# Natural scores taken ahead of the image tokens' softmax, and two feeds moved into cross-attention's drain

## The chip, the cores and the metric

The kernel runs on one core of a Trainium2 chip. The metric is the device time of one execution in microseconds (us), lower is better. Five engines work side by side, each through its own list of instructions in order: TensorE (PE in the profile; PEld is its weight loads), VectorE (DVE), ScalarE (ACT), GpSimd (POOL) and SyncE (SP, which here only starts transfers). They meet at semaphores alone: an instruction may wait until a counter that another engine raises has reached a number.

## The reference

Two stages over x of 4 batches, 512 rows, 160 columns, with a context of 77 tokens. The first is a cross-attention with 20 heads of width 8, in which the last 4 context tokens (image tokens) have a softmax of their own; the second is a transformer block: self-attention and cross-attention (20 heads of width 64) and a gated feed-forward, each behind a layer norm.

```python
def _L0_xattn_ref(hidden_states, encoder_hidden_states, spatial_mask, W_q, W_k, W_v, W_k_ip, W_v_ip, W_out, b_out):
    # HEADS = 20, head width Dh = 8, NUM_TOKENS = 4, SEM_SCALE = 0.5
    ...
    text_ehs = encoder_hidden_states[:, :-NUM_TOKENS]        # 73 text tokens
    ip_ehs = encoder_hidden_states[:, -NUM_TOKENS:]          # 4 image tokens
    q = heads(hidden_states @ W_q)
    k_t = heads(text_ehs @ W_k); v_t = heads(text_ehs @ W_v)
    scores_t = jnp.einsum('bhsd,bhtd->bhst', q, k_t) * attn_scale
    probs_t = jax.nn.softmax(scores_t, axis=-1)
    text_out = jnp.einsum('bhst,bhtd->bhsd', probs_t, v_t)
    ...
    k_ip = heads(ip_ehs @ W_k_ip); v_ip = heads(ip_ehs @ W_v_ip)
    attn_scores = jnp.einsum('bhsd,bhnd->bhsn', q, k_ip) * attn_scale
    qsem = _l2norm(jnp.einsum('bhst,bte->bhse', probs_t, text_ehs))
    sem = jnp.einsum('bhse,bne->bhsn', qsem, _l2norm(ip_ehs))
    probs_ip = jax.nn.softmax(attn_scores + SEM_SCALE * sem, axis=-1) * spatial_mask[None, None, :, None]
    ip_out = jnp.einsum('bhsn,bhnd->bhsd', probs_ip, v_ip)
    ...
    return (text_out + ip_out) @ W_out + b_out + hidden_states

def _L1_xattn_ref(x, context, ...):                          # HEADS = 20, DHEAD = 64, FF_INNER = 640
    n = _layer_norm(x, ln1_g, ln1_b)
    x = x + _attention(n, n, a1_wq, a1_wk, a1_wv, a1_wo, a1_bo)
    n = _layer_norm(x, ln2_g, ln2_b)
    x = x + _attention(n, context, a2_wq, a2_wk, a2_wv, a2_wo, a2_bo)
    x = _geglu_ff(_layer_norm(x, ln3_g, ln3_b), ff_w1, ff_b1, ff_w2, ff_b2) + x   # a * gelu(gate) @ w2 + b2
    return x

# x (4, 512, 160), ctx_2048 (4, 77, 256), fside_S_0 (512,)
x = _L0_xattn_ref(x, ctx_2048, fside_S_0, ...)
x = _L1_xattn_ref(x, ctx_2048, ...)
```

## The kernel before

All of it is written by hand: one block of code for each engine, in which every instruction stands in the order in which it runs, with its waits written out (`need_at(signal, n)`, `wait_ge`). No scheduler decides anything. Rows are tiled by 128 (RT = 4 row tiles to a batch), and there are 8 banks of 128 x 512 floats that TensorE writes (`bank[0]` to `bank[7]`).

**First attention.** The functions `first_slot(b, u)` of TensorE, ScalarE and VectorE walk over 4 batches b with 20 slots u each. In a slot of batch b, work for the batch ahead (c = b + 1, where `after` holds) and for the one behind (b - 1, where `past` holds) is mixed in. For the batch ahead, TensorE computes the natural scores, row tile by row tile (`natural_scores(c, i)`, L1607, slots 11, 14, 15, 16), into banks 0 to 3. VectorE takes them (`take_natural(c, i)`): the maximum over the text tokens (L1130) and a copy of the image tokens' scores to `ip_s[c]` (L1131), and then raises `nat0_taken`. Banks 0 to 3 are also where the transposed scores of batch b are made (`scores0(b, j)`, L1554 and L1556), so the last of these, j = 4 in slot 12, waits until the first natural tile is taken. For the batch behind, VectorE runs the image tokens' softmax: `ip_scores(b - 1, 0..4)` (L1084, L1089, L1092, L1094, L1096) in slots 10 to 13 and `ip_probs` after them; L1092 adds the scores in `ip_s[b - 1]` to the semantic term. Before the change `ip_s[2]` lies where `ip_s[0]` lay, so `take_natural(2, 0)` stands behind `ip_scores(0, 2)`. GpSimd meanwhile spreads the next batch's Gram matrix (L587) and splits weights into leading and rest parts (L558 to L569).

**Self-attention** follows (some 265 to 880 us) and is not touched.

**Cross-attention.** `cross_step(g)` runs over 40 head pairs g = 10 b + p, with steps 40 to 42 as a drain. In step g TensorE makes the scores of pair g (L2174), mixes the values of pair g - 3 (L2186), makes the queries of pair g + 1 and turns the probabilities of pair g - 2 (L2195). Between these a pair goes through VectorE (maximum, difference, sum), ScalarE (exp), GpSimd (the product with the inverse sum) and copies on ScalarE and VectorE. From step 39 on there are no new queries or scores to fill TensorE.

**Feed-forward.** `feed(n)`, n = 5 b + f, makes two 128 x 512 products, gate and value, with 4 matmuls each (L1528 to L1531); `gate(n)` is ScalarE's gelu (L918) and `hidden(n)` VectorE's product (L1479). Between the feeds stand output products: for batch 0 the projections of the last cross-attention batch, `project2(3, i)` (L2108), later `ff_out(b - 1, i)` (L2236), and the turning of norm rows for the next batch, `turn_rows` (L1536), which VectorE prepares (`norm_rows`, L991 and L993) and takes away (`norm_columns`, L963 to L970). Here l = 2 B + 1 + b counts the layer norms. Before the change `feed(n)` itself turns the rows behind its matmuls, and the product comes after that. `feed(0)` stands in step 40 of the drain, all others behind step 42.

## Time and profile before

| | us |
|---|---|
| median of 3 runs | 1220.57 (1219.15 to 1221.03) |
| the profiled execution | 1220.49 |
| its span in the trace | 1218.8 |
| PE busy | 1121.5 (92%) |
| DVE busy | 806.9 (66%) |
| ACT busy, POOL busy | 496.5, 496.4 (41% each) |

The span runs from the first to the last instruction; 1.7 us of the execution lie around it. The granted clock is TensorE's, in parts of full speed (2.4 GHz): 1.00 is full, 0.50 is 1.2 GHz.

### The profile page before, as it was taken

The page shows a single profiled execution, that of the slowest core. Times are in us where ns is not written, and L with a number is a line of the kernel's source. Part 1 is how long each engine was busy: PE and PEld are TensorE (multiplying, and loading weights), DVE is VectorE, ACT ScalarE, POOL GpSimd, SP SyncE. Part 2 cuts the span into 40 slices and gives each one's busy share as a digit, 9 for nine tenths or more (in the row PEclk, how much of TensorE's full clock was granted, in tenths as well). Part 3 has the DMA queues.
Part 4 walks back from the last instruction along what each step waited for, and adds up shares of the span by engine and source line. Part 5 has one row for each costly group of instructions (what it writes and reads, how often), then busy time and mean ns, then how long its engine had stood idle before and what let it go on. Part 6 is the DMA issues. An engine that isn't in the chain of part 4 may idle for free.

```text
span 1218.8 us, 18355 instructions
## 1 busy us (share of the span) xinstructions
PE 1121.5 (92%) x7156; PEld 695.1 (57%) x7156; DVE 806.9 (66%) x1561; ACT 496.5 (41%) x724; POOL 496.4 (41%) x288
## 2 busy tenths in 40 slices
PE   7689798898999999999999999998988999998898
PEld 5344444345555655556555565554555677776777
DVE  5464657676776676666776667665338787878583
ACT  2446364444445333443334433444234444344211
POOL 5424463407745444444544656445303423122000
PEclk9699898899999999999999999998998999999999
DMA  6010102000000000000000000001000000000001
GB/s 140 1 44 1 44 1 55 1 1 1 1 1 1 1 1 1 1 23 1 1 1 1 22 1 1 1 20 68 25 1 12 23 1 1 1 1 2 1 12 33
DMA packets 17716, 16.63 MB, mean 14 GB/s; under 512 B 4428, under 2 KB 15072, under 8 KB 17632
## 3 DMA queue, kind: packets, MB, share of 16 engines
q1 hardware_dynamic: 15200, 13.84, 4.3%
q10 hardware_dynamic: 2431, 1.63, 0.5%
q8 instruction: 58, 0.95, 0.3%
q14 instruction: 27, 0.21, 0.1%
HBM read 14.15 MB, written 1.31 MB: 13 GB/s over the span
## 4 chain that ended last, share of the span: by engine, by line
PE 77%; DVE 13%; issue 5%; ACT 3%; DMA 0%; POOL 0%; SPq 0%; POOLq 0%; DVEq 0%; ACTq 0%
PE scores L1935 10%; PE scores L1894 9%; PE scores L1528 5%; PE scores L1570 4%; PE scores L1876 4%; PE scores L2108 4%; PE scores L1898 3%; PE scores L1969 3%; PE scores L1530 3%; PE scores L1529 3%; PE scores L1531 3%; PE scores L2186 3%; PE scores L2174 3%; PE scores L2195 2%; PE scores L1948 2%
## 5 line engine op out<-in xcount | busy, mean ns | idle before, releaser
L1284 DVE TENSOR_REDUCE nmax<-scores 128x2 fp32r<-128x1024 f32 x160 | 195.5, 1222 | 63.8 <-PE scores L1876 63.6
L848 ACT ACTIVATE prob<-scores 128x1024 f32<-128x1024 f32 x108 | 105.5, 1025 | 157.3 <-PE scores L1898 157.3
L635 POOL TENSOR_TENSOR ksum<-prob 128x1024 f32<-128x1024 f32 x27 | 64.8, 2401 | 220.7 <-PE scores L1948 179.5
L687 ACT ACTIVATE attnT<-scores 13x512 f32<-13x512 f32 (+2 forms) x142 | 83.7, 589 | 174.2 <-PE scores L1935 79.6
L659 POOL TENSOR_TENSOR prob<-prob,inv 128x616 f32<-128x616 f32 x40 | 50.7, 1269 | 191.6 <-DVE inv L1445 191.6
L1935 PE MATMUL scores<-prob,vals 128*64 128x512 f32 x432 | 104.6, 605 | 0.0
L848 ACT ACTIVATE probT<-scores 128x1024 f32<-128x1024 f32 x52 | 50.9, 1025 | 79.1 <-PE scores L1898 79.1
L1894 PE MATMUL scores<-q_hi,k_hi 64*128 64x512 f32 x320 | 65.6, 403 | 10.7 <-issue 8.4
L1876 PE MATMUL scores<-k_hi,q_hi 64*128 64x512 f32 x320 | 72.2, 445 | 2.4 <-DVE nmax L1284 1.4
L1898 PE MATMUL scores<-mrow,ones_r 64*128 64x512 f32 x320 | 66.6, 408 | 7.8 <-DVE mrow L1290 7.7
L639 POOL TENSOR_TENSOR ksum<-ksum,prob 128x1024 f32<-128x1024 f32 x27 | 64.3, 2383 | 5.0 <-ACT prob L848 3.0
L687 ACT ACTIVATE heads_room<-scores 128x512 f32<-128x512 f32 x60 | 35.9, 598 | 74.8 <-PE scores L2186 48.7
L642 POOL TENSOR_TENSOR ksum<-ksum,prob 128x1024 f32<-128x1024 f32 x27 | 65.0, 2409 | 2.1
L635 POOL TENSOR_TENSOR ksum<-probT 128x1024 f32<-128x1024 f32 x13 | 31.3, 2404 | 84.3 <-PE scores L1948 84.3
L1894 PE MATMUL scores<-q_lo,k_hi 64*128 64x512 f32 x320 | 64.5, 395 | 0.0
L1894 PE MATMUL scores<-q_hi,k_lo 64*128 64x512 f32 x320 | 64.5, 395 | 0.0
L1043 DVE TENSOR_TENSOR probT<-scores,prob 73x512 f32<-73x512 f32 x60 | 40.9, 681 | 35.0 <-PE scores L1570 26.4
L602 POOL TENSOR_TENSOR q_rn<-n2g,minus_half 128x20 f32<-128x20 f32 (+1 forms) x7 | 53.6, 7659 | 9.2 <-DVE n2g L1073 9.2
L687 ACT ACTIVATE vals<-scores 128x512 f32<-128x512 f32 (+5 forms) x72 | 36.7, 511 | 39.0 <-PE scores L1850 14.3
L1935 PE MATMUL scores<-probT,vals 128*64 128x512 f32 x208 | 51.5, 617 | 0.0
L2174 PE MATMUL scores<-vals,heads_room 64*128 64x77 f32 x640 | 45.1, 280 | 5.5 <-DVE prob L1433 3.0
L1935 PEld LDWEIGHTS scores<-prob,vals 128*64 128x64 f32 x432 | 26.3, 136 | 41.4 <-issue 36.7
(331 smaller groups left out, 2620.5 us busy)
## 6 DMA issues: line engine op xcount, KB each, us to landing
resid<-x ACTq DMA_DIRECT2D x4, 320.0 KB, 5.8
w2v<-L_xattn_a_wv SPq DMA_DIRECT2D x1, 1280.0 KB, 7.2
w2k<-L_xattn_a_wk SPq DMA_DIRECT2D x1, 1280.0 KB, 5.7
out<-attnT SPq DMA_DIRECT2D x4, 320.0 KB, 2.5
wo<-L_xattn_a_wo SPq DMA_DIRECT2D x1, 800.0 KB, 5.1
w2o<-L_xattn_a_wo SPq DMA_DIRECT2D x1, 800.0 KB, 7.2
w_room<-L_xattn_a_wq SPq DMA_DIRECT2D x2, 320.0 KB, 3.2
w_room<-L_xattn_a_wq SPq DMA_DIRECT2D x8, 80.0 KB, 3.0
```

Source lines behind the costliest of these rows:

```text
L635: nc.gpsimd.tensor_tensor(total, a[:, 0:2 * BANK], a[:, 2 * BANK:4 * BANK], ALU.add)\
L639: nc.gpsimd.tensor_tensor(total, total, c[:, 0:2 * BANK], ALU.add).then_inc(ksum_step.up(), 1)
L642: nc.gpsimd.tensor_tensor(total, total, c[:, 2 * BANK:4 * BANK], ALU.add)\
L687: nc.scalar.activation(out, in_, ACT.Copy, scale=scale).then_inc(done.up(), 1)
L848: nc.scalar.activation(ring[(2 * g + c // 2) % 3][:, half:half + 2 * BANK], two, ACT.Exp)\
L1284: nc.vector.tensor_reduce(nmax[:, g % 2, i, 0:D1 + 1:D1], scores[:, 0:2, :], X, ALU.max, negate=True)\
L1528: mm(out, w[0][:, c], n_hi[:, n, :], start=True, stop=False)
L1876: last = mm(bank[h], q_hi[half, g % QK, i * P:(i + 1) * P], k_hi[half, g % QK, :], start=True, stop=True)
L1894: mm(out[h], k[half, g % QK, keys_c], q[half, g % QK, :], start=(n == 0), stop=False)
L1898: last = mm(out[h], ones_r[half, :], mrow[half, :], start=False, stop=True)
L1935: last = mm(bank[6][half, :], vals[:, c, (2 * p + h) * D1:(2 * p + h + 1) * D1], ring[(2 * g + c // 2) % 3][:, at:at + BANK], start=(c == ...
L2174: last = mm(bank[h][:, i * NT:(i + 1) * NT], qcol2[half, g % 2, i * P:(i + 1) * P], kT2[half, p, b * NT:(b + 1) * NT], start=True, stop=True)
```

## The change

In the first attention, VectorE takes the first natural tile in slot 11 ahead of `ip_scores(b - 1, 1)`, and `ip_scores(b - 1, 2)`, the addition, moves to slot 12. For this `ip_s` gets a room of its own for batch 2 (columns of `vals` that are free then), so that its wait goes; the tiles' layout becomes two halves of two row tiles.

At the end of cross-attention, `feed(0)` stands in step 39 (behind the values of pair 36) and `feed(1)` in step 40 (behind those of pair 37), each ahead of the turning of probabilities there. They need other banks: `feed_bank(n)` gives feed 0 the banks 2 and 3 and then 0 and 4 in turn. ScalarE's `gate(1)` moves into step 41. The turning of norm rows becomes a function `next_rows(n)` that stands behind the output product instead of ahead of it.

```diff
--- before.py
+++ after.py
@@ -188,8 +188,10 @@
         ring = [prob[:, 0, :], prob[:, 1, :], probT[:, :, :].rearrange("p c q -> p (c q)")]
         room = ksum[:, :, :].rearrange("p h q -> p (h q)")
         flat_w0 = w0_room[:, :, :, :].rearrange("p s k n -> p (s k n)")
-        ip_s = [room[:, 320 * (i % 2):320 * (i % 2) + 320].rearrange("p (h k) -> p h k", k=NIP) for i in range(B - 1)]
-        ip_s.append(flat_w0[:, 0:320].rearrange("p (h k) -> p h k", k=NIP))
+
+        ip_s = [room[:, 320 * i:320 * i + 320].rearrange("p (a x) -> p a x", a=2) for i in range(2)]
+        ip_s.append(vals[:, 2:4, 2 * BANK:2 * BANK + 160])
+        ip_s.append(flat_w0[:, 0:320].rearrange("p (a x) -> p a x", a=2))
         ip_p = [room[:, 640:960].rearrange("p (h k) -> p h k", k=NIP)] * (B - 1)
         ip_p.append(flat_w0[:, 320:640].rearrange("p (h k) -> p h k", k=NIP))
         flatT = probT[:, :, :].rearrange("p c q -> p (c q)")
@@ -380,6 +382,10 @@
         EARLY_SCALES, SCALES = 4, 6
         SLOTS = H
 
+
+        def feed_bank(n):
+            return 2 if n == 0 else 4 * ((n - 1) % 2)
+
         def live(g):
             return 0 <= g < G
 
@@ -915,7 +921,7 @@
                 act.wait_ge(ffg_mm.handle, n + 1)
                 if n >= 2:
                     act.wait_ge(h_ready.handle, n - 1)
-                nc.scalar.activation(gated[:, n % 2, :], bank[1 + 4 * (n % 2)], ACT.Gelu,
+                nc.scalar.activation(gated[:, n % 2, :], bank[1 + feed_bank(n)], ACT.Gelu,
                                      bias=b1[:, FT + f:FT + f + 1]).then_inc(gelu_done.up(), 1)
 
             for p in range(PAIRS):
@@ -925,9 +931,9 @@
             queries2(0)
             for g in range(G + 3):
                 cross_step(g)
-                if g == G:
-                    gate(0)
-            for n in range(1, B * FT):
+                if g >= G and g - G < 2:
+                    gate(g - G)
+            for n in range(2, B * FT):
                 gate(n)
 
         @block.vector
@@ -1089,7 +1095,8 @@
                     nc.vector.scalar_tensor_tensor(p, p, SEM_SCALE, ip_rn[:, b:b + 1, :].broadcast_to(per_head),
                                                    ALU.mult, ALU.mult).then_inc(ip_step.up(), 1)
                 if k == 2:
-                    nc.vector.tensor_tensor(p, p, ip_s[b], ALU.add).then_inc(ip_step.up(), 1)
+                    halves_p = p.rearrange("p (a h) k -> p a (h k)", a=2)
+                    nc.vector.tensor_tensor(halves_p, halves_p, ip_s[b], ALU.add).then_inc(ip_step.up(), 1)
                 if k == 3:
                     nc.vector.tensor_reduce(mx4[:, :], p, X, ALU.max).then_inc(ip_step.up(), 1)
                 if k == 4:
@@ -1123,12 +1130,11 @@
                     need_at(m0_tr, b)
                 if b == B - 1 and i == 0:
                     need_at(prep_mm, B)
-                if 2 <= b < B - 1 and i == 0:
-                    need_at(ip_step, 4 * (b - 2) + 3)
                 s0 = scores[:, 0:4, 0:NG * KT].rearrange("p r (j k) -> p r j k", j=NG)
                 to = nmx[:, i, :].rearrange("p (r x) -> p r x", r=GH)[:, :, 0:NG]
                 nc.vector.tensor_reduce(to, s0[:, :, :, 0:NTX], X, ALU.max, negate=True).then_inc(dve.up(), 1)
-                nc.vector.tensor_copy(ip_s[b].rearrange("p (i r j) n -> p i r j n", i=RT, r=GH)[:, i, :, :, :],
+                tile = ip_s[b][:, i // 2, i % 2 * H * NIP:(i % 2 + 1) * H * NIP]
+                nc.vector.tensor_copy(tile.rearrange("p (r j n) -> p r j n", r=GH, j=NG),
                                       s0[:, :, :, NTX:NT]).then_inc(nat0_taken.up(), 1)
 
             def lane_rest(out, one, leading, need, n, mask, done):
@@ -1205,12 +1211,12 @@
                     vip_columns(c)
                 if past and u == 10:
                     ip_scores(b - 1, 0)
+                if after and u == 11:
+                    take_natural(c, 0)
                 if past and u == 11:
                     ip_scores(b - 1, 1)
+                if past and u == 12:
                     ip_scores(b - 1, 2)
-                if after and u == 11:
-                    take_natural(c, 0)
-                if past and u == 12:
                     ip_scores(b - 1, 3)
                 if past and u == 13:
                     ip_scores(b - 1, 4)
@@ -1476,7 +1482,7 @@
                 l = 2 * B + 1 + b
                 need_at(gelu_done, n + 1)
                 need_at(ffa_mm, n + 1)
-                nc.vector.scalar_tensor_tensor(hid[b % 2][:, f, :], bank[4 * (n % 2)], b1[:, f:f + 1],
+                nc.vector.scalar_tensor_tensor(hid[b % 2][:, f, :], bank[feed_bank(n)], b1[:, f:f + 1],
                                                gated[:, n % 2, :], ALU.add, ALU.mult).then_inc(h_ready.up(), 1)
                 if l < 3 * B:
                     if f == 0:
@@ -2162,6 +2168,42 @@
             queries2(0)
             need_at(v2_evac, 3)
 
+            def feed(n):
+                b, f = divmod(n, FT)
+                l = 2 * B + 1 + b
+                if n == 0:
+                    pe.wait_ge(wf1_split, 4)
+                    pe.wait_ge(wf2_in, 16)
+                    need_at(o2_added, RT * (B - 1))
+                if f == 0:
+                    need_at(n_ready, RT * l)
+                if n >= 2:
+                    need_at(h_ready, n - 1)
+                weight_columns(bank[1 + feed_bank(n)], wf1, FF + f * P, b % 2).then_inc(ffg_mm.up(), 1)
+                weight_columns(bank[feed_bank(n)], wf1, f * P, b % 2).then_inc(ffa_mm.up(), 1)
+
+
+            def next_rows(n):
+                b, f = divmod(n, FT)
+                l = 2 * B + 1 + b
+                if l < 3 * B and 1 <= f <= 2:
+                    if n > 1:
+                        need_at(n_ready, RT * l + 2 * f - 2)
+                    if n == 1:
+                        need_at(h_ready, 1)
+                    turn_rows(l, 2 * f - 2, bank[3])
+                    turn_rows(l, 2 * f - 1, bank[2])
+
...
             def cross_step(g):
                 b, p = divmod(g, PAIRS)
                 l = B + 1 + b
@@ -2188,6 +2230,11 @@
                     last.then_inc(pv2_mm.up(), 1)
                 if live(g + 1):
                     queries2(g + 1)
+                if g == G - 1:
+                    feed(0)
+                if g == G:
+                    need_at(d2_ready, G)
+                    feed(1)
                 if live(g - 2):
                     need_at(p2_ready, g - 1)
                     for h in range(2):
@@ -2210,49 +2257,19 @@
                         need_at(v2_evac, 3 * (b + 1) + p - 7)
                     values2(b + 1, p - 7, bank[2])
 
-            def feed(n):
-                b, f = divmod(n, FT)
-                l = 2 * B + 1 + b
-                if f == 0:
-                    need_at(n_ready, RT * l)
-                if n >= 2:
-                    need_at(h_ready, n - 1)
-                weight_columns(bank[1 + 4 * (n % 2)], wf1, FF + f * P, b % 2).then_inc(ffg_mm.up(), 1)
-                weight_columns(bank[4 * (n % 2)], wf1, f * P, b % 2).then_inc(ffa_mm.up(), 1)
-                if l < 3 * B and 1 <= f <= 2:
-                    if n > 1:
-                        need_at(n_ready, RT * l + 2 * f - 2)
-                    turn_rows(l, 2 * f - 2, bank[3])
-                    if n == 1:
-                        need_at(v2_evac, 3 * B)
-                    turn_rows(l, 2 * f - 1, bank[2])
-
...
             for g in range(G + 3):
                 cross_step(g)
-                if g == G:
-                    pe.wait_ge(wf1_split, 4)
-                    pe.wait_ge(wf2_in, 16)
-                    need_at(d2_ready, G)
-                    feed(0)
             need_at(pt2_a, G)
             need_at(pt2_b, G)
             for n in range(1, B * FT):
                 b, f = divmod(n, FT)
-                feed(n)
+                if n > 1:
+                    feed(n)
                 if b == 0:
                     project2(B - 1, n - 1, bank[6])
                 elif f < RT:
                     ff_out(b - 1, f)
+                next_rows(n)
             for i in range(RT):
                 ff_out(B - 1, i)
 
```

On VectorE, batch 1, slots 11 to 13, from the weighted Gram product of slot 11 on. Before:

```order
L1084 TENSOR_TENSOR ksum<-sx,q_rn 128x320
L1043 TENSOR_TENSOR probT<-scores,prob 73x512
L1089 SCALAR_TENSOR_TENSOR ksum<-ksum,ip_rn 128x320
L1092 TENSOR_TENSOR ksum<-ksum 128x320
L1130 TENSOR_REDUCE attnT<-scores 128x4x5
L1131 COPY ksum<-scores 128x80
L1043 TENSOR_TENSOR probT<-scores,prob 73x512
L1094 TENSOR_REDUCE mx<-ksum 128x80
```

After:

```order
L1090 TENSOR_TENSOR ksum<-sx,q_rn 128x320
L1049 TENSOR_TENSOR probT<-scores,prob 73x512
L1135 TENSOR_REDUCE attnT<-scores 128x4x5
L1137 COPY vals<-scores 128x80
L1095 SCALAR_TENSOR_TENSOR ksum<-ksum,ip_rn 128x320
L1049 TENSOR_TENSOR probT<-scores,prob 73x512
L1099 TENSOR_TENSOR ksum<-ksum 128x320
L1101 TENSOR_REDUCE mx<-ksum 128x80
```

(Lines are counted in each kernel's own file and lie up to some forty apart.) The maximum over the natural scores and its copy (now to `vals`) stand directly behind the product of slot 11; the scaling by `ip_rn` follows them, and the addition on `ksum` stands behind the product of slot 12. Batch 2 has the same move.

On TensorE, steps 39 and 40, from the turning in step 38 on (`wq` holds the feed-forward's first weight here). Before:

```order
L2195 MATMUL scores<-ident,prob 77x128 x8
L2174 MATMUL scores<-vals,heads_room 128x77 x8
L2186 MATMUL scores<-probT,prob 64x512 x2
L2195 MATMUL scores<-ident,prob 77x128 x8
L2186 MATMUL scores<-probT,prob 64x512 x2
L2195 MATMUL scores<-ident,prob 77x128 x8
L1528 MATMUL scores<-n_hi,wq_hi 128x512
```

After:

```order
L2242 MATMUL scores<-ident,prob 77x128 x8
L2216 MATMUL scores<-vals,heads_room 128x77 x8
L2228 MATMUL scores<-probT,prob 64x512 x2
L1534 MATMUL scores<-n_hi,wq_hi 128x512
L1535 MATMUL scores<-n_hi,wq_lo 128x512
L1536 MATMUL scores<-n_lo,wq_hi 128x512
L1537 MATMUL scores<-n_tail,wq_tail 128x512
L1534 MATMUL scores<-n_hi,wq_hi 128x512
L1535 MATMUL scores<-n_hi,wq_lo 128x512
L1536 MATMUL scores<-n_lo,wq_hi 128x512
L1537 MATMUL scores<-n_tail,wq_tail 128x512
L2242 MATMUL scores<-ident,prob 77x128 x8
```

The eight matmuls of the first feed now stand directly behind the values of pair 36, ahead of the turning of pair 37.

On TensorE, the end of the drain. Before, from the turning of pair 39 on:

```order
L2195 MATMUL scores<-ident,prob 77x128 x8
L2186 MATMUL scores<-probT,prob 64x512 x2
L1528 MATMUL scores<-n_hi,wq_hi 128x512
L1529 MATMUL scores<-n_hi,wq_lo 128x512
L1530 MATMUL scores<-n_lo,wq_hi 128x512
L1531 MATMUL scores<-n_tail,wq_tail 128x512
L1528 MATMUL scores<-n_hi,wq_hi 128x512
L1529 MATMUL scores<-n_hi,wq_lo 128x512
L1530 MATMUL scores<-n_lo,wq_hi 128x512
L1531 MATMUL scores<-n_tail,wq_tail 128x512
L1536 MATMUL scores<-ident,nrows 128x128 x4
L2108 MATMUL scores<-w2o,heads_room 128x160 x10
```

After, from the turning of pair 38 on:

```order
L2242 MATMUL scores<-ident,prob 77x128 x8
L2228 MATMUL scores<-probT,prob 64x512 x2
L2242 MATMUL scores<-ident,prob 77x128 x8
L2228 MATMUL scores<-probT,prob 64x512 x2
L2114 MATMUL scores<-w2o,heads_room 128x160 x10
L1542 MATMUL scores<-ident,nrows 128x128 x4
L1534 MATMUL scores<-n_hi,wq_hi 128x512
```

The feed that stood between the last values and the projection is gone from there, and the projection (`w2o`) stands ahead of the four turnings of norm rows.

## Rows read from the trace of the kernel before

**Rows 1.** The page's chain that ended last: shares of the span by engine.
```profile
PE 77%; DVE 13%; issue 5%; ACT 3%; DMA 0%; POOL 0%; SPq 0%; POOLq 0%; DVEq 0%; ACTq 0%
```
**Rows 2.** Stretches, TensorE: length, busy us (instructions), granted clock, DMA share, GB/s.
```profile
88.00:90.00 2.00, 2.00 (x21) 0.50 0.00 0
...
130.00:132.00 2.00, 0.00 (x0) 0.94 0.39 104
132.00:134.00 2.00, 1.64 (x9) 0.50 0.00 0
```
**Rows 3.** Timeline, VectorE, batch 1: start, us, operation, [idle before <-releaser].
```profile
128.16 0.47 DVE L1089 SCALAR_TENSOR_TENSOR ksum<-ksum,ip_rn 128x320 f32<-128x320 f32 x1
...
130.39 1.68 DVE L1130 TENSOR_REDUCE attnT<-scores 128x20 f32<-128x1460 f32 x1
```
**Rows 4.** Timeline, TensorE, batch 1.
```profile
132.36 0.80 PE L1554 MATMUL scores<-k_lo,krep 32*128 32x512 f32 x4 [2.69 <-DVE ksum L1131]
...
139.68 0.42 PE L1607 MATMUL scores<-krep,q_hi 32*128 32x78 f32 x6
```
**Rows 5.** Line 1092's instructions: ns min/median/max, first and last start.
```profile
L1092 DVE TENSOR_TENSOR ksum<-ksum x3: 492/1592/1593, 128.7 to 244.8; 128x320 f32<-128x320 f32 x3
```
**Rows 6.** Timeline, GpSimd, batch 1.
```profile
128.08 1.84 POOL L587 COPY vals<-gram 73x1460 f32<-73x1460 f32 x1 [0.79 <-ACT gram L687]
```
**Rows 7.** Timeline, TensorE, the same place in batch 0.
```profile
77.66 0.51 PE L1554 MATMUL scores<-q_lo,krep 32*128 32x512 f32 x4 [0.97 <-DVE ksum L1131]
...
82.19 0.30 PE L1607 MATMUL scores<-krep,q_lo 32*128 32x78 f32 x3
```
**Rows 8.** Timeline, TensorE, the same place in batch 2.
```profile
189.73 0.79 PE L1554 MATMUL scores<-q_lo,krep 32*128 32x512 f32 x4 [2.44 <-DVE w_room L1131]
...
195.80 0.31 PE L1607 MATMUL scores<-krep,q_lo 32*128 32x78 f32 x3
```
**Rows 9.** Timeline, TensorE, the end of cross-attention.
```profile
1118.90 1.08 PE L2186 MATMUL scores<-probT,prob 77*64 77x512 f32 x4 [0.33 <-ACT probT L687]
...
1120.66 1.10 PE L2195 MATMUL scores<-ident,prob 128*77 128x128 f32 x8 [0.68 <-POOL prob L659]
...
1124.23 1.22 PE L2186 MATMUL scores<-probT,prob 77*64 77x512 f32 x4 [2.47 <-ACT probT L687]
...
1132.64 1.08 PE L2186 MATMUL scores<-probT,prob 77*64 77x512 f32 x4 [0.83 <-ACT probT L687]
...
1136.05 2.88 PE L2108 MATMUL scores<-w2o,heads_room 128*128 128x160 f32 x20
...
1138.66 0.50 PE L1528 MATMUL scores<-n_hi,wq_hi 128*128 128x512 f32 x1
```
**Rows 10.** Timeline, ScalarE, the last pair's heads.
```profile
1133.75 0.60 ACT L687 ACTIVATE heads_room<-scores 128x512 f32<-128x512 f32 x1 [1.75 <-PE scores L2186]
```
**Rows 11.** Timeline, VectorE, the first output rows after cross-attention.
```profile
1139.04 0.33 DVE L1423 TENSOR_TENSOR resid<-scores,resid 128x160 f32<-128x160 f32 x1 [6.50 <-PE scores L2108]
```
**Rows 12.** Timeline, TensorE, the third norm row and the product behind it.
```profile
1144.03 0.44 PE L1536 MATMUL scores<-ident,nrows 128*128 128x128 f32 x2 [3.21 <-DVE n_tail L970]
...
1144.94 4.56 PE L2108 MATMUL scores<-w2o,heads_room 128*128 128x160 f32 x20
```
**Rows 13.** Timeline, TensorE, feed-forward of batches 1 and 0.
```profile
1158.38 0.50 PE L1528 MATMUL scores<-n_hi,wq_hi 128*128 128x512 f32 x1
...
1160.35 1.52 PE L2236 MATMUL scores<-ksum,vals 128*128 128x160 f32 x10
...
1161.60 0.51 PE L1528 MATMUL scores<-n_hi,wq_hi 128*128 128x512 f32 x1
...
1163.59 0.60 PE L1536 MATMUL scores<-ident,nrows 128*128 128x128 f32 x4
```
**Rows 14.** Timeline, VectorE, the norm columns of those rows.
```profile
1164.53 0.71 DVE L963 TENSOR_SCALAR cols<-scores,gain,shift 128x128 f32<-128x128 f32 x2
```
**Rows 15.** A stretch of the feed-forward: busy us by engine, then granted clock, DMA.
```profile
1158.70:1193.60 34.90, 32.09 (x175) 26.68 (x174) 31.54 (x103) 6.61 (x10) 2.02 (x2) 1.00 0.03 10
```

18 lines of the change are left out of this document (9 added, 9 removed).

## The prediction

> **What bounds the kernel now.** I read the page's chain first: TensorE holds 77% of the chain that ended last and VectorE 13% [rows 1]. So a microsecond counts where TensorE waits, or where it runs at half speed. Next come the stretches of TensorE with the granted clock, and there the two places of the change stand out. In batch 1 of the first attention no matmul runs from 130 to 132 us, and right behind that the granted clock is 0.50, which is 1.2 GHz [rows 2]. Then I read the timeline engine by engine around each gap: which instruction ends TensorE's wait, and what that engine did before it.
>
> In batch 1 the wait is 2.69 us and ends with VectorE's copy of the image tokens' scores [rows 4]. VectorE takes the natural tile only from 130.39 on, since the scaling at 128.16 and the addition behind it stand ahead [rows 3]. The reader is to see that the addition alone lasts 1.59 us there and 0.49 us elsewhere [rows 5]; in the long case a GpSimd copy of 1.84 us runs beside it from 128.08 on [rows 6]. Batch 2 has the same picture with a wait of 2.44 us [rows 8]; batch 0, which has no image tokens behind it, waits 0.97 us [rows 7].
>
> At the end of cross-attention TensorE waits 0.68 and 2.47 us in the drain [rows 9], and 3.21 us for VectorE's norm columns before the third norm row is turned; the projection behind that takes 4.56 us where the one before took 2.88, for its clock is the lower level [rows 9, 12]. VectorE had itself been idle for 6.50 us, until the first projection was there [rows 11]: the projection came too late, not VectorE.
>
> **Part 1, the takes.** Removed from ahead of the take in batches 1 and 2: the scaling and the addition. The tile's maximum can start when the scaling started, 128.16 plus some 0.1, instead of 130.39 [rows 3]: 2.15 us, if the natural scores are ready, and they are made just before. That leaves about 0.5 us of the 2.69. For batch 2, whose wait is 0.25 shorter [rows 4, 8], I take 1.9. Sum of the waits 4.05.
>
> The half speed that follows is worth about as much again. From the last transposed scores to the second natural tile TensorE takes 7.32 us in batch 1 (132.36 to 139.68) [rows 4], 6.07 in batch 2 [rows 8], and 4.53 in batch 0 [rows 7], where the wait of 0.97 brought no fall. The matmuls are the same. If the clock stays up, 2.79 and 1.54 come back; if it falls all the same, nothing. I take both, by the row of batch 0, whose wait is nearest to the one left: 4.33.
>
> Against this stands the moved addition. GpSimd goes on splitting weights all through slot 12, so the scaling and the addition may still wait for it, now in front of the Gram product of slot 13. Their cost by the rows lies between 0 and 1.1 us each (1.59 less 0.49) [rows 5], in two batches between 0 and 4.4. Part of it lies beside TensorE's own work, so I take 0.9 for each batch: 1.8. In batch 3 the addition moves too, but stands at its short 0.49 with nobody waiting; I cost it at nothing, and at 0.5 if TensorE should wait there.
>
> The Trainium skill, SBUF — State Buffer, "Who interferes with whom", says that a VectorE instruction with two inputs in SBUF locks against a GpSimd instruction that reads SBUF, and that whichever starts second blocks to the end. The trace agrees: the addition started 0.6 us after GpSimd's copy and ended some 0.35 us after it (128.7 + 1.59 against 128.08 + 1.84) [rows 5, 6]. By that rule alone the move frees nobody from the lock, and both moved instructions would pay in full, 4.4 instead of my 1.8.
>
> And the clock may fall later. In the stretch of the natural tiles batch 0 stands at 0.50 between 88 and 90 us [rows 2]: TensorE waits there for each take. Batch 1 passes that stretch at full speed now, a few us after its own fall; without this fall it looks like batch 0. A fall costs between 0 and 2.79; I take the mean of the two measured, 2.2. Part 1: 4.05 + 4.33 - 1.8 - 2.2 = 4.4 us.
>
> **Part 2, the feeds in the drain.** A feed is 1.97 us (1158.38 to 1160.35) [rows 13]. Feed 0 goes behind the values of pair 36 at 1118.90 and fills the waits of 0.68 and 2.47 [rows 9]; the turning it delays is needed only by copies shortly before 1124.23, so it hides. Feed 1 goes behind the values at 1124.23, ahead of the next turning. This delays that pair, and with it ScalarE's table load and gelu, which stand in front of the later copies; but feed 0 no longer stands there, and the half speed behind 1124.23 should go. I let the last values be 0.4 us later than 1132.64, between 0 and 1.97. What gates the projection is then ScalarE's copy of the last heads, which ends at 1134.35 [rows 10]. So it starts at about 1134.85 instead of 1136.05: 1.2 us.
>
> **Part 3, products ahead of norm rows.** With the turnings behind the product, the first two add 0.4 us between the projection and the next feed. Then a feed (1.97) and the second projection (1136.05 to 1138.66, 2.61 us [rows 9]) run before the third row is wanted: 5.0 us. VectorE needs, from the end of the first projection, 0.38 until it adds the output at 1139.04 [rows 9, 11] and 4.99 from there to 1144.03 [rows 12]: 5.4. Of the 3.21 some 0.3 stays; 2.9 goes. What is late next is again VectorE's norm chain, by these 0.3. With the wait the fall goes: 4.56 less 2.88 is 1.7. Together with part 2: 1.2 + 2.9 + 1.7 - 0.4 = 5.4 us. Bounds: 1.0 if the fall comes back at another place and the last values are late by the full feed; 6.5 if nothing waits.
>
> In the feed-forward of the next batches the same swap works the other way. There VectorE is busy 31.54 of 34.90 us [rows 15], hardly less than TensorE's 32.09. An output product of 1.25 us (1160.35 to 1161.60) now stands ahead of the turning at 1163.59 [rows 13]; the columns could start at 1163.59 + 1.25 + 0.35 = 1165.2 (the 0.35 is an estimate from half the turning of 0.60), but VectorE is ready at 1164.53 [rows 14]. That is 0.66 lost, in two batches 1.3. At the last turning a product of 1.25 has been done in the wait instead of behind it. Net 0.1 lost.
>
> **Sum.** 4.4 + 5.4 - 0.1 = 9.7 us. The profiled execution took 1220.49, of which the span is 1218.8; the median of the runs, 1220.57, is the same within 0.1. Forecast 1210.8 us.
>
> **Rivals.**
> The clock does not come back (shorter waits, but half speed falls into the same stretches, as in batch 0). For it: batch 0 falls between 88 and 90 without any long wait ahead [rows 2]; the drain still has waits behind the feeds, 0.83 us ahead of 1132.64 [rows 9]. Against it: the two longest waits are each followed directly by the fall, and they shrink. Then 4.05 - 1.8 and 5.4 - 1.7 and -0.1 are left, 5.9 us: 1214.6.
> Nothing falls and nothing locks: 4.05 + 4.33 + 5.4 - 0.1 = 13.7 us: 1206.8. For it: batch 1 passes its natural tiles at full speed today. Against it: rows 2 and 5.
> VectorE swallows it: all that TensorE gains ahead of the feed-forward is waited out at its norm columns, and part 1 at the image tokens' later steps. About 1220. For it: rows 15. Against it: its 6.50 us of idle time [rows 11].
> Slower: VectorE sets the pace from the first norm row on. Then every turning comes one product later: two projections of 2.61 and four products of 1.25, 10.2 us, and the drain's gain is waited out except for its 1.2. With part 1 kept that is 1220.5 + 10.2 - 4.4 - 1.2 = 1225.1. It decides where VectorE's idle time ahead of its first norm columns, 6.50 us now [rows 11], is shorter than the product put ahead, 2.61; so it is far off.
>
> **How the numbers follow.** Forecast 0.48, no clock back 0.26, nothing falls 0.17, swallowed 0.05, slower 0.04. A measurement here can tell 0.2% (2.4 us). The first three are faster: 0.91; same 0.05, slower 0.04. The range must take in the first three with the lock's bounds: 1206.5 to 1216.
>
> **What would show it.** Right: the wait of line 1554's successor in batches 1 and 2 falls to about 0.5 us and the granted clock stays 1.00 behind it; the projection of row tile 0 starts 1.2 us earlier on the drain's own scale; the 3.21 falls below 0.5, and the second projection takes about 2.9. The steps fail singly if the additions still last 1.6 us and the Gram product of slot 13 is late; if the clock is 0.50 in the natural tiles of batch 1 or in the drain; if VectorE shows idle time ahead of line 963's columns above 0.7 us. The prediction as a whole is wrong if TensorE's waits shrink and reappear at VectorE's norm columns.

## The result and the profile after

| | before | changed |
|---|---|---|
| median of five executions, us | 1220.96 | 1213.82 |
| lowest to highest | 1219.15 to 1221.95 | 1205.12 to 1214.22 |
| profiled execution, its span | 1220.49, 1218.8 | 1206.08, 1204.3 |
| mean granted clock in it | 0.969 | 0.974 |

The ratio of the changed kernel's time to the other's is 0.9919 with a 95% interval of 0.9902 to 0.9936. That is 9.9 us, where the medians differ by 7.1: with executions in two groups the two measures need not agree. The forecast was 1210.8 us, its range 1206.5 to 1216. The changed kernel's groups are 1205.1 to 1206.1 and 1213.8 to 1214.2; the profile shows one of the faster. A second profile, of the same kernel run again, shows one at 1214.18. Cutting the spans at four landmarks on TensorE's timeline tells where the time went: the text keys' product in slot 11 (L1653, now L1659), the turned maxima in slot 17 (L1681, now L1687), the values of pair 36 (L2186, now L2228) and feed 5 (L1528, now L1534). Each number is the difference of two starts.

| stretch, us | before | changed, 1206.08 | changed, 1214.18 |
|---|---|---|---|
| start to batch 0's keys | 73.92 | 73.38 | 74.20 |
| natural tiles of batch 0 (slots 11 to 17) | 19.07 | 16.71 | 19.07 |
| to batch 1's keys | 33.47 | 32.90 | 33.68 |
| natural tiles of batch 1 | 22.96 | 18.01 | 20.32 |
| to batch 2's keys | 34.66 | 34.66 | 35.67 |
| natural tiles of batch 2 | 23.04 | 20.34 | 18.01 |
| to the values of pair 36 | 911.78 | 912.01 | 915.18 |
| drain, to feed 5 | 39.48 | 35.60 | 35.60 |
| feed 5 to the end | 60.42 | 60.69 | 60.67 |
| sum (span) | 1218.80 | 1204.30 | 1212.40 |

Three rows hold the change: natural tiles of batches 1 and 2 (7.65 us less in the one profile, 7.67 in the other), the drain (3.88 less in both) and the end (0.27 or 0.25 more). That is 11.3 us in either, against this one profile of the kernel before. The rest, 3.2 us less or 4.9 more, lies where no instruction was moved.

The chain is made of the same engines as before [rows 1]:

```profile
PE 78%; DVE 13%; issue 4%; ACT 3%; DMA 0%; POOL 0%; SPq 0%; DVEq 0%; ACTq 0%
```

TensorE's stretches (length, busy us, granted clock, DMA share, GB/s), to lay beside [rows 2]: the clock is 1.00 through the place of the old wait, and at the lower level some us later and in the drain.

```profile
126.00:128.00 2.00, 1.47 (x12) 1.00 0.62 173
128.00:130.00 2.00, 2.00 (x15) 1.00 0.00 0
134.00:136.00 2.00, 1.72 (x21) 0.62 0.81 247
136.00:138.00 2.00, 2.00 (x6) 0.52 0.21 67
...
1124.00:1126.00 2.00, 2.00 (x9) 0.59 0.00 0
1126.00:1128.00 2.00, 2.00 (x10) 0.56 0.00 0
```

TensorE's timeline, the last transposed scores and the second natural tile of batches 1 and 2, as in [rows 4, 8]:

```profile
126.73 0.50 PE L1560 MATMUL scores<-k_lo,krep 32*128 32x512 f32 x4 [0.53 <-DVE vals L1137]
...
131.25 0.42 PE L1613 MATMUL scores<-krep,q_hi 32*128 32x78 f32 x6
...
179.40 0.51 PE L1560 MATMUL scores<-q_lo,krep 32*128 32x512 f32 x4 [0.53 <-DVE w_room L1137]
...
183.93 0.31 PE L1613 MATMUL scores<-krep,q_lo 32*128 32x78 f32 x3
```

The waits of 2.69 and 2.44 us are 0.53, and the way to the second tile is 4.52 and 4.53 us, the time of batch 0 [rows 7], where it was 7.32 and 6.07. VectorE in batch 1, and GpSimd beside it, as in [rows 3, 6]:

```profile
124.76 1.68 DVE L1135 TENSOR_REDUCE attnT<-scores 128x20 f32<-128x1460 f32 x1
...
126.50 0.97 DVE L1095 SCALAR_TENSOR_TENSOR ksum<-ksum,ip_rn 128x320 f32<-128x320 f32 x1
...
128.00 0.47 DVE L1099 TENSOR_TENSOR ksum<-ksum 128x320 f32<-128x320 f32 x1
...
130.65 0.81 DVE L1103 TENSOR_TENSOR ksum<-ksum,mx 128x320 f32<-128x320 f32 x1
```

```profile
126.41 0.72 POOL L564 CAST wq_hi<-w2o 128x640 fp32r<-128x640 f32 x1
127.08 0.98 POOL L565 CAST wq_tail<-w2o 128x640 fp32r<-128x640 f32 x1
...
129.86 1.24 POOL L572 TENSOR_TENSOR wq_tail<-wq_tail,minus_hi 128x640 fp32r<-128x640 f32 x1
```

The addition takes 0.47 where it took 1.59; the scaling takes 0.97 instead of 0.47, and the subtraction behind them 0.81 where the same line took 0.48 elsewhere. The scaling ends 0.34 us after the GpSimd cast that it met (127.47 against 127.13), the subtraction 0.36 after its own (131.46 against 131.10).

The drain on TensorE, to lay beside [rows 9, 12]:

```profile
1108.01 1.08 PE L2228 MATMUL scores<-probT,prob 77*64 77x512 f32 x4 [0.33 <-ACT probT L693]
1109.02 0.49 PE L1534 MATMUL scores<-n_hi,wq_hi 128*128 128x512 f32 x1
...
1113.34 1.08 PE L2228 MATMUL scores<-probT,prob 77*64 77x512 f32 x4 [1.32 <-ACT probT L693]
...
1118.18 1.08 PE L2228 MATMUL scores<-probT,prob 77*64 77x512 f32 x4 [0.83 <-ACT probT L693]
...
1122.05 1.08 PE L2228 MATMUL scores<-probT,prob 77*64 77x512 f32 x4 [1.76 <-DVE probT L1462]
...
1123.91 4.63 PE L2114 MATMUL scores<-w2o,heads_room 128*128 128x160 f32 x20 [0.78 <-ACT heads_room L693]
1128.38 0.60 PE L1542 MATMUL scores<-ident,nrows 128*128 128x128 f32 x4
...
1130.69 2.88 PE L2114 MATMUL scores<-w2o,heads_room 128*128 128x160 f32 x20
...
1134.28 0.44 PE L1542 MATMUL scores<-ident,nrows 128*128 128x128 f32 x2 [0.20 <-DVE nrows L999]
```

From the values of pair 36 to the first projection it is 15.90 us instead of 17.15. The wait of 3.21 is 0.20, and the second projection takes 2.88 instead of 4.56. But the first one, which took 2.88, now takes 4.63: the half speed has moved to it.

### The profile page after: what moved, and what is told of

The parts are those of the page before. It is cut to its first block, busy times and chain, and to the rows that moved or that the text cites. A ratio compares the mean times of both kernels' runs of the same rounds, so it can differ in the third digit from the quotient of the medians.

```text
span 1204.3 us, 18355 instructions
## 1 busy us (share of the span) xinstructions
PE 1115.3 (93%) x7156; PEld 692.6 (58%) x7156; DVE 806.5 (67%) x1561; ACT 496.3 (41%) x724; POOL 496.5 (41%) x288
## 4 chain that ended last, share of the span: by engine, by line
PE 78%; DVE 13%; issue 4%; ACT 3%; DMA 0%; POOL 0%; SPq 0%; DVEq 0%; ACTq 0%
PE scores L1941 10%; PE scores L1900 9%; PE scores L1534 6%; PE scores L1576 4%; PE scores L1882 4%; PE scores L2114 4%; PE scores L1904 3%; PE scores L1535 3%; PE scores L1536 3%; PE scores L1975 3%; PE scores L1537 3%; PE scores L2216 3%; PE scores L2228 3%; PE scores L2242 2%; PE scores L1954 2%
## 5 line engine op out<-in xcount | busy, mean ns | idle before, releaser
L1900 PE MATMUL scores<-q_hi,k_hi 64*128 64x512 f32 x320 | 65.5, 403 | 10.7 <-issue 8.5
```

The source lines that it names most:

```text
L1900: mm(out[h], k[half, g % QK, keys_c], q[half, g % QK, :], start=(n == 0), stop=False)
```

## The experiments

All medians are in us, with the lowest and highest execution. The kernel before ran again beside them, with medians of 1219.5 to 1221.3 and executions from 1215.9 to 1223.0; each ratio below is a kernel's time over that of the kernel before, with a 95% interval. "First attention" is the way from batch 0's keys to batch 2's turned maxima, "to pair 36" the way from there to the values of pair 36, "drain" and "end" as above. These stretches are from one profile of each kernel. The table sums up what follows.

| kernel | median (range) | first attention | to pair 36 | drain | end |
|---|---|---|---|---|---|
| before | 1220.96 (1219.15 to 1221.95) | 133.20 | 911.78 | 39.48 | 60.42 |
| changed | 1213.82 (1205.12 to 1214.22) | 122.62 | 912.01 | 35.60 | 60.69 |
| e5, changed again | 1212.71 (1205.82 to 1214.18) | 126.75 | 915.18 | 35.60 | 60.67 |
| e1, part 1 alone | 1214.24 (1209.95 to 1218.13) | 126.75 | 915.24 | 39.50 | 60.40 |
| e2, parts 2 and 3 | 1216.32 (1213.71 to 1219.02) | 130.38 | 912.25 | 35.59 | 60.64 |
| e13, part 2 alone | 1220.68 (1212.51 to 1222.07) | 133.51 | 912.00 | 39.23 | 60.38 |
| e11, part 3 alone | 1216.37 (1211.24 to 1217.52) | 133.93 | 909.49 | 36.13 | 60.73 |
| e3, rows first in later batches | 1213.72 (1207.22 to 1214.16) | 126.60 | 912.17 | 35.61 | 60.42 |
| e8, before, old waits filled | 1218.28 (1212.67 to 1220.60) | 129.72 | 912.11 | 39.51 | 60.39 |
| e6, drain filled | 1204.90 (1202.01 to 1207.80) | 123.35 | 909.05 | 33.92 | 60.73 |
| e7, natural tiles filled | 1202.72 (1202.27 to 1208.22) | 120.24 | 915.25 | 35.60 | 60.73 |
| e9, both filled | 1200.45 (1199.25 to 1206.91) | 120.22 | 908.82 | 33.92 | 60.73 |
| e10, five places | 1205.74 (1201.60 to 1206.75) | 120.22 | 911.11 | 33.91 | 60.70 |
| e12, three places | 1198.70 (1197.88 to 1201.69) | 120.22 | 908.25 | 33.92 | 60.72 |

**Each half alone.** Part 1, with the new room of `ip_s`, and the drain as before:

```diff
...
+                if after and u == 11:
+                    take_natural(c, 0)
                 if past and u == 11:
                     ip_scores(b - 1, 1)
+                if past and u == 12:
                     ip_scores(b - 1, 2)
-                if after and u == 11:
-                    take_natural(c, 0)
-                if past and u == 12:
                     ip_scores(b - 1, 3)
...
```

> Only the first part: the take of the first natural tile ahead of the image tokens' scaling and addition, the end of cross-attention as before. Theory (waits of 2.15 and 1.9 us go, and the half speed behind them goes too): TensorE's way from the start of batch 1's Gram product to the turned maxima is about 18 us instead of 22.96, batch 2's about 20.3 instead of 23.04, together 7.6 us, so 1213 us; 1209.5 where batch 0 keeps full speed as well. Prediction's own number (a new fall in batch 1 costs 2.2): 1216. Rival (the changed kernel's gain in the first attention came from batch 0's clock, which the change does not touch): at most 4 us from the waits, 1216.5 to 1219, with batch 1 and 2 still at half speed in slot 12.

Measured: ratio 0.9955 (0.9936 to 0.9974), that is 5.5 us (3.2 to 7.8). First attention is 6.45 us shorter, the drain untouched.

Parts 2 and 3 with VectorE's order as before:

```diff
+                if g == G - 1:
+                    feed(0)
+                if g == G:
+                    need_at(d2_ready, G)
+                    feed(1)
...
                 elif f < RT:
                     ff_out(b - 1, f)
+                next_rows(n)
```

> Only the second and third part: feeds in the drain and products ahead of norm rows, with VectorE's order in the first attention as before. Theory (the changed kernel's trace: 3.9 us from the drain, 0.3 lost in the feed-forward): 1217 us, with the first projection at half speed (about 4.6 us). Prediction's number: 5.3 us, 1215.2, with both projections at about 2.9 us. Rival (the drain only moves the wait): 1219.5 to 1221.

Measured: ratio 0.9970 (0.9954 to 0.9987), 3.7 us (1.6 to 5.6); drain 3.89 us shorter, end 0.22 longer. First attention is 2.8 shorter here without an edit in its order, in a stretch that varies by itself. The two halves make 9.2 us together, both at once 9.9 by the ratio, so no dependence on each other shows within these intervals.

**The drain taken apart.** Part 3 alone:

```diff
...
                 elif f < RT:
                     ff_out(b - 1, f)
+                next_rows(n)
...
```

> The kernel before with part 3 alone: output products ahead of the norm rows, the feeds where they stood. From the values of pair 36 to feed 5 the kernel before takes 39.5 us and the changed one 35.6. Theory: the wait of 3.21 us and the half speed of the second projection go, and nothing falls at the first projection, since the fall of this drain stays where it was, on the transposes and feed 0 behind 1124: 34.8 to 35.3 us in that stretch, so the feeds of part 2 bring nothing beside it, and a time 4 to 5 us below the kernel before. Rival: the feeds of part 2 bring their 1.2 us here too; then the stretch is 36.5 to 37 us and the time 2.5 to 3 us below.

Measured: ratio 0.9969 (0.9955 to 0.9983), 3.8 us (2.1 to 5.5), as much as parts 2 and 3 together. The stretch of 36.1 lies between both expectations, since the half speed ahead of the projections (1120 to 1131 us in this profile) lasted longer than in the kernel before, where it was over by 1129. Behind it all went as the theory said; TensorE's timeline, the first two projections and the fourth norm row:

```profile
1136.81 2.88 PE L2108 MATMUL scores<-w2o,heads_room 128*128 128x160 f32 x20
...
1141.86 2.88 PE L2108 MATMUL scores<-w2o,heads_room 128*128 128x160 f32 x20
...
1145.43 0.44 PE L1536 MATMUL scores<-ident,nrows 128*128 128x128 f32 x2 [0.20 <-DVE nrows L993]
```

Part 2 alone (the drain of e2, rows first again):

```diff
+                next_rows(n)
                 if b == 0:
                     project2(B - 1, n - 1, bank[6])
                 elif f < RT:
                     ff_out(b - 1, f)
-                next_rows(n)
```

> The kernel before with part 2 alone: two feeds in the drain, and the norm rows still ahead of the output products. From the values of pair 36 to feed 5 the kernel before takes 39.5 us, part 3 alone 36.1, both parts 35.6. Theory: the first projection starts 0.8 to 1.25 us earlier (the rows in front of it take 0.4), it runs at half speed (4.6 us instead of 2.9) as in the changed kernel, and the wait of some 3 us for the third norm row stays, since VectorE still gets the first projection late; the fall behind that wait comes or not: 38 to 41 us in the stretch, and a time within 2 us of the kernel before. Rival: the feeds bring their 1.2 us and no new fall, 37 to 38 us, 1 to 2.5 us below the kernel before.

Measured: ratio 0.9998 (0.9981 to 1.0015), nothing. TensorE's timeline:

```profile
1134.12 1.08 PE L2228 MATMUL scores<-probT,prob 77*64 77x512 f32 x4 [1.76 <-DVE probT L1462]
1135.13 0.66 PE L1542 MATMUL scores<-ident,nrows 128*128 128x128 f32 x4
1135.89 2.98 PE L2114 MATMUL scores<-w2o,heads_room 128*128 128x160 f32 x20
...
1143.98 1.32 PE L1542 MATMUL scores<-ident,nrows 128*128 128x128 f32 x4 [3.25 <-DVE n_tail L976]
1145.10 5.34 PE L2114 MATMUL scores<-w2o,heads_room 128*128 128x160 f32 x20
```

The projection starts 15.80 us after the values of pair 36, 1.35 earlier than before; the wait for VectorE's chain still lasts 3.25 us. The third norm row is turned 1.24 us earlier as well (23.89 us after those values instead of 25.13), but from there to feed 5 it is 15.34 instead of 14.35: the half speed behind the wait, with the second projection at 5.34 instead of 4.56, takes 1.0 of it back. One part of my theory fell: the first projection ran at 2.98, not 4.6. Here the turnings of the norm rows stand where the changed kernel has its idle 0.78 us.

**The feed-forward of the later batches.** Rows ahead of the product again for the batches behind batch 0, all else as changed:

```diff
-                elif f < RT:
-                    ff_out(b - 1, f)
-                next_rows(n)
+                    next_rows(n)
+                else:
+                    next_rows(n)
+                    if f < RT:
+                        ff_out(b - 1, f)
```

> The changed kernel, but in the feed-forward of batches 1 to 3 the norm rows stand ahead of the output product again; only batch 0 keeps the product first. Theory (prediction: 0.66 us of VectorE's time lost at two places, 1.25 won at the last): the same time as the changed kernel within 0.3 us. Rival (the products ahead of the rows are a pure loss where VectorE sets the pace): 1.3 us faster than the changed kernel, seen from feed 5 to the end of the trace, where the changed kernel takes 60.7 us and the kernel before 60.4.

The medians cannot tell the two (1213.72 and 1213.82). The profile can: the end takes 60.42 with rows first, 60.69 with products first, and over all fourteen profiles 60.38 to 60.42 and 60.64 to 60.73. The swap costs 0.3 us there.

**Why one kernel has different times.** The changed kernel again, without an edit:

> The changed kernel once more, as the partner of the three kernels below and for a second profile of it. Its five executions lay at 1205.1 to 1206.1 (two) and 1213.8 to 1214.2 us (three). Theory: the 8 us between the groups are stretches at half speed that come or stay away (the profile at 1206.1 has none in batch 0's natural tiles, 86 to 94 us, where the kernel before has one of some 2.4 us); then an execution near 1214 shows more windows at 0.50, and the instructions between them last as long as in the other. Rival: the 8 us are waits, which come at other places.

Measured: 1205.82 to 1214.18, with two executions between the groups (1208.0 and 1211.4); the profile shows the slowest. Its stretches on TensorE (length, busy, granted clock, DMA share, GB/s), and then the same stretches in the first profile of the changed kernel:

```profile
90.00:92.00 2.00, 2.00 (x6) 0.50 0.00 0
...
146.00:148.00 2.00, 2.00 (x12) 0.50 0.00 0
...
280.00:282.00 2.00, 2.00 (x12) 0.50 0.00 0
492.00:494.00 2.00, 2.00 (x9) 0.50 0.00 0
```

```profile
90.00:92.00 2.00, 2.00 (x18) 1.00 0.00 0
...
146.00:148.00 2.00, 2.00 (x14) 1.00 0.03 8
...
280.00:282.00 2.00, 2.00 (x22) 1.00 0.00 0
492.00:494.00 2.00, 1.98 (x14) 1.00 0.00 0
```

In the same two microseconds TensorE gets through 6 to 12 instructions at 0.50 and 14 to 22 at 1.00. The theory holds: by the table of stretches 2.36 us in batch 0, 2.31 in batch 1 (2.33 the other way in batch 2) and 3.17 in self-attention. Two of these reach into the stretch behind, with 0.78 and 1.01. The 0.82 at the start is left open. The rival, other waits, does not hold: of the 8.1 us between the two spans 7.0 are longer busy time of TensorE (1122.3 against 1115.3 us, 7156 instructions in either).

**Does standing still bring the half speed?** The kernel before, VectorE as late as ever, but TensorE turns the unit matrix 11 times (result unused) while it waits in batches 1 and 2:

```diff
+            def fill7(n):
+                for _ in range(n):
+                    nc.tensor.transpose(bank[7][:, 0:P], ident[:, :], ident[:, :])
...
+                if after and past and u == 12:
+                    need_at(a0T_ready, 2 * b - 1)
+                    fill7(11)
                 if u == 12:
                     scores0(b, NG - 1)
```

> The kernel before, with 11 unneeded transposes of the unit matrix ahead of the last transposed scores in batches 1 and 2, in the long wait for VectorE's take (2.69 and 2.44 us); their result is not used. The wait's end stays where it is. Theory: the half speed behind it comes from standing still, so it goes though VectorE's take is as late as before: from the last transposed scores to the second natural tile 4.5 us instead of 7.3 and 6.1, and 3 to 4.3 us less in all, unless a new fall comes some us later (it did in batch 2 of the changed kernel, 2.3 us). Rival: the fall does not hang on this wait; then the stretch stays at 6 to 7.3 us and the time at 1220.

TensorE's timeline, batch 1, to lay beside [rows 4], and its stretches:

```profile
130.49 1.42 PE L1541 MATMUL scores<-ident 128*128 128x128 f32 x11 [0.93 <-ACT vals L687]
132.22 0.51 PE L1558 MATMUL scores<-k_lo,krep 32*128 32x512 f32 x4 [0.31 <-DVE ksum L1131]
...
136.74 0.42 PE L1611 MATMUL scores<-krep,q_hi 32*128 32x78 f32 x6
```

```profile
132.00:134.00 2.00, 1.78 (x14) 1.00 0.00 0
...
144.00:146.00 2.00, 2.00 (x22) 0.50 0.00 0
```

The old wait ends when it did (132.22 against 132.36), and still the way to the second tile is 4.52 us, not 7.32 (4.53 in batch 2, not 6.07). So the 2.8 and 1.5 us behind the waits come from TensorE having stood still, and not from VectorE. But the clock falls 10 us later, behind the shorter waits of the natural tiles, and batch 1 as a whole is only 0.5 us shorter; batch 2 has no fall and is 3.15 shorter (19.89 instead of 23.04). Measured: ratio 0.9973 (0.9956 to 0.9989), 3.3 us.

**Filling the waits that are left.** Into the changed kernel, first the drain:

```diff
                 cross_step(g)
+                if g == G + 1:
+                    fill7(10)
+                if g == G + 2:
+                    fill7(4)
```

> The changed kernel with 10 unneeded transposes of the unit matrix in front of the last pair's values (where TensorE waits 1.76 us) and 4 in front of the first projection (0.78 us); their result is not used. Theory: the first projection runs at half speed (4.63 us where 2.88 is the normal time) because TensorE stood still for 1.76 + 0.78 us shortly before; with the waits filled the granted clock stays at 1.00 from 1124 to 1128 and about 1.75 us come back, less up to 0.3 for the transposes in the way: 1.4 to 1.8 us less than the changed kernel. Rival: the fall is set by something else than these waits, or comes only later, in the second projection; then 0 to 0.3 us more.

```profile
1117.95 1.25 PE L1547 MATMUL scores<-ident 128*128 128x128 f32 x10
1119.88 1.08 PE L2232 MATMUL scores<-probT,prob 77*64 77x512 f32 x4 [0.68 <-issue]
1120.89 0.66 PE L1547 MATMUL scores<-ident 128*128 128x128 f32 x4
1121.74 2.95 PE L2118 MATMUL scores<-w2o,heads_room 128*128 128x160 f32 x20 [0.19 <-ACT heads_room L693]
```

On this timeline of TensorE the projection takes 2.95 us instead of 4.63, and the drain is 33.92, 1.68 us shorter, as the theory said. The median is 7.8 us below the changed kernel's, more than the drain gives. In its profile the way to pair 36 is 3 to 6 us shorter as well (909.05 against 912.01 and 915.18), which the edit does not touch; why, no run shows.

Then the natural tiles:

```diff
+                if after and u in (15, 16):
+                    fill7(21 - u)
                 if past and u in (12, 16):
                     turn_heads(b - 1, (12, 16).index(u), bank[7])
```

> The changed kernel with 6 and 5 unneeded transposes in front of the natural scores of row tiles 2 and 3 in batches 0 to 2, where TensorE waits 0.6 to 1.0 us for VectorE's takes; their result is not used. Theory: the falls in these stretches (after the changed kernel's profile 134 to 137 and 188 to 195 us; in the kernel before also 86 to 95) follow these repeated waits; filled, the stretch from the second natural tile to the turned maxima is 9.7 us in batches 1 and 2 and 8.4 in batch 0 in every execution, and the kernel's slower executions lose 2 to 5 us. Rival: the falls come all the same, since they go back to the matmuls with few columns and not to standing still; then the time is the same or up to 1 us longer by the transposes in the way.

Measured: 1202.72, ratio 0.9859 (0.9838 to 0.9880); the profile is that of the slowest execution, 1208.22. The natural tiles take 16.62, 18.00 and 18.01 us, and with this fill they do so in all four kernels that have it: no fall. (The 9.7 and 8.4 us of the expectation are the parts of these behind the second tile.)

Both together:

> The changed kernel with the unneeded transposes of both earlier kernels: 10 and 4 in the drain of cross-attention, 6 and 5 in the natural tiles of batches 0 to 2. Alone these gave 1204.9 and 1202.7 us where the changed kernel had 1212.7. Theory: each takes its own stretches at half speed away, so their gains of the profiles add: the first projection 1.7 us shorter than in the kernel that fills the tiles alone, which gives about 1201. Rival: the total is limited, a fall that is avoided at one place comes at the next wait (the kernel that filled the tiles alone shows one at 314 to 318 and one at 484 to 490 us which others lack); then about 1202.7 again.

Measured: 1200.45, ratio 0.9861 (0.9834 to 0.9889); first attention 120.22 and drain 33.92. The stretches add as the theory said; the executions still lie in two groups, 1199.3 to 1201.0 and 1206.2 to 1206.9.

Three more places (`fill_with(n, one)` is `fill7` with a bank of one's choice; the place in self-attention is left out here):

```diff
...
+                if g == 5:
+                    fill_with(7, bank[2])
                 if element(b) and 4 <= p <= 7:
...
                     turn_rows(l, p - 4, bank[3])
+                if g == 5:
+                    fill_with(8, bank[2])
```

> The kernel that fills both places, with unneeded transposes in three more waits that each have half speed behind them in every profile so far: 18 in front of the last pair's row maxima in self-attention (2.72 us of waiting at 828.9 to 831.6) and 7 and 8 in batch 0 of cross-attention (0.99 and 1.20 us, 915.6 to 918.2). Theory: the half speed there (6 to 8 us of it at each place in every kernel, so 3 to 4 us lost each) goes with the waits: 5 to 7 us less than the kernel that fills both places. Rival: the clock falls there anyway, a little later, or the transposes come too late to count: within 1 us of it.

Measured: 1205.74, no gain. Of the three places one was missed: the 18 transposes stood one pair too late, where nothing waits, and there they cost TensorE their own 2.18 us. In cross-attention the half speed behind 918 us went, but in this profile there is one at 902 to 908 us that the others have not. So the last kernel fills the missed wait alone, on top of both:

```diff
                 if c == 0:
+                    if g == G - 2:
+                        need_at(exp_done, e)
+                        fill_with(18, bank[4])
                     need_at(mrow_ready, g + 1)
```

> The kernel that fills the drain and the natural tiles (1200.5 us), with 18 unneeded transposes at one more place: TensorE's wait of 2.72 us for the row maxima of the last pair but one in self-attention (828 to 831 us in it). The kernel with five filled places was meant to do this, but its 18 transposes ran at the pair behind, at 842 us, where nothing waits. Theory: the half speed behind 831 us (0.50 for 3 to 6 us in every profile, 1.5 to 3 us lost) goes with the wait: 1.5 to 3 us less, 1198 to 1199. Rival: the fall comes all the same or goes to the next wait, and the time stays within 1 us of 1200.5, or the executions spread so widely (1199.3 to 1206.9 there) that 2 us cannot be seen in the median; the profile tells then.

TensorE's timeline there, and behind it the same place in the changed kernel:

```profile
825.60 2.18 PE L1551 MATMUL scores<-ident 128*128 128x128 f32 x18
828.42 0.50 PE L1917 MATMUL scores<-mrow,ones_r 64*128 64x512 f32 x2 [0.64 <-DVE mrow L1296]
828.76 0.39 PE L1910 MATMUL scores<-q_hi,k_hi 64*128 64x512 f32 x2
```

```profile
831.58 0.80 PE L1904 MATMUL scores<-mrow,ones_r 64*128 64x512 f32 x2 [2.72 <-DVE mrow L1296]
832.18 0.63 PE L1900 MATMUL scores<-q_hi,k_hi 64*128 64x512 f32 x2
```

The products behind the wait take 0.50 and 0.39 instead of 0.80 and 0.63. That the fill did this is likely, not certain: twelve of the thirteen profiles without it show the half speed there, but the kernel with part 3 alone does not. There TensorE stood still just as long and ran on at full speed, which the recorded expectation ("in every profile") overlooked:

```profile
845.26 0.50 PE L1898 MATMUL scores<-mrow,ones_r 64*128 64x512 f32 x2 [2.72 <-DVE mrow L1290]
```

Measured: 1198.70, ratio 0.9824 (0.9807 to 0.9842): 21 us below the kernel before, 14 to 15 below the changed one, by work that nobody reads. Against the two profiles of the changed kernel 6.6 and 10.7 us of this lie in first attention, the drain and the filled place of self-attention. The rest, 1.1 and 5.0 us, lies where nothing was filled.

## Why the prediction came out as it did

The time lies in the range, 3.0 us above the forecast. The direction and the two places were right; three of the steps were not (the locks, the size of the new fall, the fall that should go with the wait). That the number came so near is in part luck: the first two were priced 3.25 us too high as losses, the third 1.5 too high as a gain, and stretches that the change does not touch took the rest. The range, too, was narrower than its own rule: with the locks at their full 4.4, "the clock does not come back" gives 1217.2, not 1216.

- **Waits of part 1 (4.05): right.** 2.16 and 1.91, together 4.07.
- **Half speed behind them (4.33): right.** 2.80 and 1.54, together 4.34. That it hangs on the standing still is shown by e8, in both batches.
- **The locks (1.8 lost): wrong, nothing is lost.** I took the price from the addition that met a 1.84 us copy and laid it on the addition again. The moved addition took 0.47; the scaling paid 0.50 and the subtraction 0.33, beside TensorE's own work, as the unchanged 4.52 us show. The Trainium skill, SBUF — State Buffer, "Who interferes with whom", has the second of two contending instructions blocked to the end of the first. The trace agrees: 0.34, 0.36 and, before, 0.34 us behind GpSimd's end. What I read from it, that both moved instructions pay in full, was my error: the price is set by what is left of GpSimd's instruction, and that was less at the new place.
- **A new fall in batch 1's natural tiles (2.2 lost): right that it comes, too large.** In the first profile the clock fell in batch 1 at no cost (9.75 us from the second tile to the turned maxima, 9.74 before) and in batch 2 with 2.3 us (12.07, 9.74 without a fall); in the second profile it was the other way round. Against the 1.58 us that batch 2 lost there before (11.32), the net loss is 0.75. So part 1 is worth 7.65 by these profiles, not 4.4. The size hangs on falls that come and go: in the profiles that fill no wait of first attention batches 1 and 2 take 44.5 to 46.0 us together with the old order of takes (four) and 36.1 to 39.1 with the new one (five).
- **Part 2 (1.2): the first projection is 1.25 us earlier, but the 1.2 is not worth having by itself.** Alone it brings nothing (e13): the wait for the third norm row stays, and the half speed behind it takes 1.0 us back.
- **Part 3 (2.9 + 1.7 - 0.4): the wait went (3.21 to 0.20), the second projection is 1.68 shorter. The step "with the wait the fall goes" failed.** The fall goes from the second projection to the first, which loses 1.75. I had named this only as the lower bound. The waits of 1.76 and 0.78 us ahead of it, which the sum did not price, were enough: filled, the projection takes 2.95 (e6). They come from part 2, which takes the feed away from there: with part 3 alone both projections take 2.88 (e11). Parts 2 and 3 give 3.88 instead of 5.4.
- **Feed-forward (0.1 lost): about 0.3.** The prediction's sign was VectorE idle for more than 0.7 us ahead of norm columns; on its timeline that is so by a little, and TensorE waits 0.71 us for the third row (1154.71).

VectorE's timeline after, the first output rows of the drain and the first norm columns of the feed-forward that it stands idle for:

```profile
1128.65 0.33 DVE L1429 TENSOR_TENSOR resid<-scores,resid 128x160 f32<-128x160 f32 x1 [6.70 <-PE scores L2114]
...
1150.60 0.73 DVE L969 TENSOR_SCALAR cols<-scores,gain,shift 128x128 f32<-128x128 f32 x2 [0.76 <-PE scores L1542]
```

- **The sum.** The places of the change gave 11.3 us, against 9.7. The medians differ by 7.1 and, in the later runs, 8.6. What lies between is half speed in stretches that the change does not touch, in batch 0 and self-attention. The forecast took these to be as in the one profile of before, and that was its largest omission: a kernel whose executions differ by 7 us (before, in the later runs) or 9 us (changed) has no single time to subtract from.

Of the rivals, "the clock does not come back" gave 1214.6, nearest to the median, and is still wrong: it came back at both old places. VectorE swallowed nothing: its idle time ahead of the first output is 6.70 us now.

Open: whether the change makes a fall in self-attention likelier. The stretch that holds it, to pair 36, was 909.5 to 912.3 in five profiles with the old order of takes. With the new one it was 908.8 to 915.3 in the seven profiles that fill nothing in it.

## What to carry to other kernels

Price a wait of TensorE with what runs behind it: here 2.7 us of standing still cost another 2.8, and shortening it more than once moved the half speed on to a later wait instead of ending it. Unneeded transposes in a free bank cost nothing inside a wait, and their full time where there is none (2.18 us in e10). The kernel with three such places is 14 us below the changed one, more than the reordering itself brought, though not all of it lies at those places. Before a reordering is judged, look where the same kernel's executions differ. In the three instructions seen here a lock between VectorE and GpSimd held VectorE until shortly after the end of GpSimd's instruction, so read its price at the new place and not at the old.
